# Splitting the next x in token layout and transposing it by DMA instead of on TensorE

### What does this kernel compute?

```python
# mixer, on layernorm(x); x is (8, 1024, 256), M = 4, TOPK = 2
gate_logits = einsum('bsd,dm->bsm', x, gate_W)
top_vals, top_idx = top_k(gate_logits, TOPK);  weights = softmax(top_vals)
g = einsum('bsd,mde->mbse', x, Wg) + bg      # v with Wv, d with Wd
x_scan = sigmoid(g) * tanh(v);  a = 0.001 + 0.998 * sigmoid(d)
h = linear_scan(x_scan, a)                   # h_t = a_t * h_(t-1) + x_t along the tokens
comb = sum(one_hot(top_idx, M) * weights[..., None], axis=-2)
mixed = einsum('bsm,mbsd->bsd', comb, h)
x = x + layernorm(mixed)
# expert, on layernorm(x): E = 8, H = 64
z = layernorm(x, ln_g, ln_b);  z_bn = batchnorm(mean(z, axis=1))
probs = softmax(z_bn @ Wr + br);  idx = argmax(probs)
h = relu(z @ W_down[idx] + b_down[idx])
y = (h @ W_up[idx] + b_up[idx]) * probs[idx]
x = x + layernorm(y)
```

### Which lines change?

For batches 1 to 7, ScalarE writes the normalised x straight as float16 in token layout (the high part), GpSimd computes the same rows in float32, VectorE subtracts the one from the other (the low part), and SyncE transposes each part with one DMA from SBUF to SBUF. Batch 0 still goes through TensorE. The 16 transposes at bank 12 are gone; what followed them in the schedule moves one bank later.

```diff
+        x_feat = sb("x_feat", [P, 2, 2, T, KT, P], F16)
+        x_tok = sb("x_tok", [P, 2, T, D], F16)
+        normed_x = sb("normed_x", [P, T, D])
...
+            def turn_x(b):
+
+                for half, split in ((0, xh_split), (1, xl_split)):
+                    sp.wait_ge(split, b.n)
+                    if half == 0:
+                        sp.wait_ge(main_filled, EVAC * b.n - EVAC + 1)
+                    sp.sem_inc(turn_begun, 1)
+                    sp.dma_start_transpose(x_feat[:, b.par, half].rearrange("p t k j -> p (t k) j"),
+                                           x_tok[:, half].rearrange("p t d -> p (t d)")).then_inc(x_fed, 16)
...
-                sp.wait_ge(x_normed, C * b.n)
+                sp.wait_ge(x_plain, b.n - 1)
                 load_x(b)
...
+                turn_x(Batch(2 * j + r + 1, 1 - r % 2, False))
                 load_expert(back)
...
+            def plain_x(nx):
+
+                pool.wait_ge(x_scaled, done(nx))
+                pool.sem_inc(plain_begun, 1)
+                for t in range(T):
+                    ins = pool.tensor_scalar(normed_x[:, t], x_in[:, nx.par, t], mul_by["x"][:, t:t + 1],
+                                             shift["x"][:, t:t + 1], ALU.mult, ALU.add)
+                ins.then_inc(x_plain, 1)
...
                 fold_x(nx)
+                plain_x(nx)
                 if pv:
                     power("a", a_root_in, a_root, pv)
...
             def normalise_x(nx, ts):
-                normalise("x", x_in[:, nx.par], x_scaled, x_normed, nx, ts)
+                for t in ts:
+                    act.wait_ge(x_scaled, done(nx))
+                    ins = act.activation(x_tok[:, 0, t], x_in[:, nx.par, t], ACT.Identity, bias=shift["x"][:, t:t + 1],
+                                         scale=mul_by["x"][:, t:t + 1])
+                if ts[-1] == T - 1:
+                    ins.then_inc(xh_split, 1)
...
-                    if i in (HIGH_X, HIGH_X + 1):
-                        high_x(nx, i - HIGH_X)
...
+            def split_x(nx):
+
+                dve.wait_ge(x_plain, nx.n)
+                dve.wait_ge(xh_split, nx.n)
+                for c in range(C):
+                    ins = dve.tensor_tensor(x_tok[:, 1, span(c)], normed_x[:, span(c)], x_tok[:, 0, span(c)],
+                                            ALU.subtract)
+                ins.then_inc(xl_split, 1)
...
                 scale_t(pv)
-                low_x(nx)
+                split_x(nx)
                 scan(bt, pcs[2])
...
+                if i == 0 and not first:
+                    pe.wait_ge(x_fed, 32 * bt.n)
...
                         finish_h(bt, pv, i)
-                        if i == 12:
-                            for c in range(C):
-                                pe.wait_ge(combined, summed_up(pv, 3, c))
-                                turn_x(nx, c)
-                        if i in (22, 24):
-                            c = (i - 22) // 2
-                            low_x_done(nx, c)
+                        if i in (23, 25):
+                            c = (i - 23) // 2
+                            pe.wait_ge(combined, summed_up(pv, 3, c))
                             turn_u(pv, c)
```

More of the change, by code:

```diff
@@ L92, in mixer_kernel @@
         normed = sb("normed", [P, T, D])
-        xh = sb("xh", [P, 2, KT, S], F16)
-        xl = sb("xl", [P, 2, KT, S], F16)
+        x_feat = sb("x_feat", [P, 2, 2, T, KT, P], F16)
+        x_tok = sb("x_tok", [P, 2, T, D], F16)
+        normed_x = sb("normed_x", [P, T, D])
         u_split = sb("u_split", [P, 2, KT, S], F16)
@@ L180, in mixer_kernel @@
         xh_ready, xl_ready = sem("xh_ready"), sem("xl_ready")
+        x_plain, xh_split, xl_split, x_fed = sem("x_plain"), sem("xh_split"), sem("xl_split"), sem("x_fed")
+        plain_begun, turn_begun = sem("plain_begun"), sem("turn_begun")
         gates_done, mix_link, margin_ready = sem("gates_done"), sem("mix_link"), sem("margin_ready")
@@ L280, in states, with feat @@
             return hid[:, pc.q % 4, tokens(None) if pc.c is None else chunk(pc.q // 4 % 2)]
+        def feat(half, b, k, c):
+            return x_feat[:, b.par, half, span(c), k, :]
         def t_rows(b):
@@ L393, in _ @@
             load_x(Batch(1, 1, False))
+            turn_x(Batch(1, 1, False))
             prefetch_x(Batch(2, 0, False))
@@ L512, in high_x @@
                         act.wait_ge(x_turned, KT * C * nx.n + KT * cc + k + 1)
-                        act.activation(xh[:, nx.par, k, chunk(cc)], ps_aux[:, KT * cc + k], ACT.Copy
-                                       ).then_inc(xh_ready, 1)
+                        act.activation(feat(0, nx, k, cc), ps_aux[:, KT * cc + k].rearrange("p (t j) -> p t j", j=P),
+                                       ACT.Copy).then_inc(xh_ready, 1)
             def shares(nx):
@@ L607, in run @@
             def run(bt, nx, pv):
[L608 to L611, removed]
+                NORM_X, MIX = (7, 29) if pv else (29, 25)
                 for i, bank in enumerate(banks(bt)):
                     if pv:
[L614 to L618, removed]
+                        if 20 <= i < 24:
+                            normalise_t(pv, pair(i, 20))
+                        if i in (24, 25):
+                            high_u(pv, i - 24)
+                        if i == 26:
                             shares(bt)
-                        if i == 27:
+                        if i == 28:
                             router_sigmoids(pv)
-                        if i == 33:
+                        if i == 34:
                             for c in range(C):
                                 hidden_part(pv, c)
-                        if i in (33, 34):
-                            high_h(pv, i - 33)
+                        if i in (34, 35):
+                            high_h(pv, i - 34)
                     elif i == 8:
@@ L763, in low_x @@
                         dve.wait_ge(xh_ready, KT * C * nx.n + KT * cc + k + 1)
-                        dve.tensor_tensor(xl[:, nx.par, k, chunk(cc)], ps_aux[:, KT * cc + k],
-                                          xh[:, nx.par, k, chunk(cc)], ALU.subtract).then_inc(xl_ready, 1)
+                        dve.tensor_tensor(feat(1, nx, k, cc), ps_aux[:, KT * cc + k].rearrange("p (t j) -> p t j", j=P),
+                                          feat(0, nx, k, cc), ALU.subtract).then_inc(xl_ready, 1)
+            def split_x(nx):
[5 more added lines that the diff above has]
+                ins.then_inc(xl_split, 1)
             def rank_mixers(nx):
@@ L1165, in turn_x, with gates @@
                 turn_rows(x_turned, c)
-            def gates(nx):
-                pe.wait_ge(xh_ready, KT * C * (nx.n + 1))
-                pe.wait_ge(xl_ready, KT * C * (nx.n + 1))
+            def gates(nx, first=False):
+                if first:
+                    pe.wait_ge(xh_ready, KT * C)
+                    pe.wait_ge(xl_ready, KT * C)
+                else:
+                    pe.wait_ge(x_fed, 32 * nx.n)
                 for t in range(T):
@@ L1173, in gates @@
                     for k in range(KT):
-                        for v in (xh, xl):
-                            ins = pe.matmul(ps_gates[:, t].rearrange("p a m -> p (a m)"), v[:, nx.par, k, tile(t)],
+                        for half in range(2):
+                            ins = pe.matmul(ps_gates[:, t].rearrange("p a m -> p (a m)"), x_feat[:, nx.par, half, t, k],
                                             gw[:, k].rearrange("p a m -> p (a m)"),
@@ L1184, in product @@
                 m, half = divmod(pc.plane, KT)
-                if pc.plane == 0 and kind == GATE:
-                    pe.wait_ge(xh_ready, KT * C * bt.n + KT * (c + 1))
-                    pe.wait_ge(xl_ready, KT * C * bt.n + KT * (c + 1))
+                if first and pc.plane == 0 and kind == GATE:
+                    pe.wait_ge(xh_ready, KT * (c + 1))
+                    pe.wait_ge(xl_ready, KT * (c + 1))
+                if i == 0 and not first:
+                    pe.wait_ge(x_fed, 32 * bt.n)
                 if first and half == 0 and c == 0:
@@ L1194, in product @@
                 for k in range(KT):
-                    for w, v in ((w_hi, xh), (w_lo, xh), (w_hi, xl)):
+                    for w, low in ((w_hi, 0), (w_lo, 0), (w_hi, 1)):
                         ins = pe.matmul(ps_main[:, i % BANKS], w[:, 3 * m + kind, k, half * P:(half + 1) * P],
-                                        v[:, bt.par, k, chunk(c)], start=(n == 0), stop=(n == 3 * KT - 1))
+                                        feat(low, bt, k, c), start=(n == 0), stop=(n == 3 * KT - 1))
                         n += 1
@@ L1264, in finish_h @@
                     if i == 0:
-                        low_x_done(bt, c)
+                        pe.wait_ge(combined, summed_up(pv, 1, c))
                         pe.wait_ge(y_used, done(pv, c))
@@ L1281, in run @@
                             pe.wait_ge(gw_lo_ready, 1)
```

(12 more changed lines are left out.)

### Where does the old version spend its time?

The page is one execution under the profiler, slowest core; times in us unless marked ns, Lnnn a source line. Parts: engine busy times, 40 slices in busy tenths (PEclk is TensorE's granted clock), DMA queues, the critical chain, the costliest instruction groups (busy, mean ns, idle before and its releaser), DMA issues. The chain is left out here.

```text
span 723.5 us, 11397 instructions
## 1 busy us (share of the span) xinstructions
PE 648.0 (90%) x3569; PEld 347.4 (48%) x3569; DVE 601.2 (83%) x1338; ACT 460.2 (64%) x819; POOL 118.4 (16%) x182
## 2 busy tenths in 40 slices
PE   3999989999999999999999999999999997698323
PEld 2455545555545555555545545455555554444211
DVE  7674999889997989889987989879988998677666
ACT  3748638875787558865887558854877566566203
POOL 2010032004310152006110241005200211001001
PEclk9989999999999999999999999999999999989655
DMA  8600130021202030101102030203000000000003
GB/s 228 182 1 0 59 117 1 1 69 40 79 1 70 3 119 2 41 30 64 55 1 70 5 118 1 70 1 117 2 0 12 31 30 0 12 0 1 0 25 103
DMA packets 34596, 31.87 MB, mean 44 GB/s; under 512 B 5814, under 2 KB 34522, under 8 KB 34522
## 3 DMA queue, kind: packets, MB, share of 16 engines
q1 hardware_dynamic: 34524, 31.00, 13.7%
HBM read 21.03 MB, written 8.39 MB: 41 GB/s over the span
## 5 line engine op out<-in xcount | busy, mean ns | idle before, releaser
L1196 PE MATMUL ps_main<-xh,w_hi 128*128 128x512 f16 x768 | 295.0, 384 | 4.8 <-ACT decay_s L535 3.3
L1196 PE MATMUL ps_main<-xh,w_lo 128*128 128x512 f16 x768 | 295.0, 384 | 0.0
L1196 PE MATMUL ps_main<-xl,w_hi 128*128 128x512 f16 x768 | 294.7, 384 | 0.0
L806 DVE TENSOR_TENSOR_SCAN hid<-decay_s,value_s 128x1024 f32<-128x1024 f32 (+1 forms) x64 | 138.1, 2158 | 6.7 <-DVE value_s L830 1.7
L535 ACT ACTIVATE value_s<-ps_main,vecs 128x512 f32<-128x512 f32 x128 | 88.7, 693 | 71.9 <-PE ps_main L1196 71.9
L535 ACT ACTIVATE decay_s<-ps_main,vecs 128x512 f32<-128x512 f32 x128 | 88.5, 691 | 65.0 <-PE ps_main L1196 60.5
L535 ACT ACTIVATE gate_s<-ps_main,vecs 128x512 f32<-128x512 f32 x128 | 88.0, 688 | 54.4 <-PE ps_main L1196 50.6
L1196 PEld LDWEIGHTS ps_main<-xl,w_hi 128*128 128x128 f16 x768 | 76.0, 99 | 93.1 <-issue 4.3
L1196 PEld LDWEIGHTS ps_main<-xh,w_hi 128*128 128x128 f16 x768 | 76.3, 99 | 91.1 <-ACT decay_s L535 4.3
L1196 PEld LDWEIGHTS ps_main<-xh,w_lo 128*128 128x128 f16 x768 | 75.9, 99 | 84.6 <-issue 3.8
L830 DVE TENSOR_TENSOR value_s<-gate_s,value_s 128x1024 f32<-128x1024 f32 (+1 forms) x72 | 79.2, 1100 | 16.8 <-ACT value_s L535 16.5
(11 more groups left out here) (162 smaller groups left out, 635.2 us busy)
## 6 DMA issues: line engine op xcount, KB each, us to landing
x_in<-in_L_attn_x SPq DMA_DIRECT2D x16, 512.0 KB, 4.4
resid<-in_L_attn_x SPq DMA_DIRECT2D x7, 1024.0 KB, 5.2
out<-resid SPq DMA_DIRECT2D x7, 1024.0 KB, 4.5
expert<-experts SPq DMA_DIRECT2D x8, 192.5 KB, 2.2
w_stage<-in_L_attn_Wg SPq DMA_DIRECT2D x4, 256.0 KB, 3.5
w_stage<-in_L_attn_Wd SPq DMA_DIRECT2D x4, 256.0 KB, 4.4
w_stage<-in_L_attn_Wv SPq DMA_DIRECT2D x4, 256.0 KB, 4.9
u_split<-in_L_ffn_W_down SPq DMA_DIRECT2D x4, 256.0 KB
```

The source lines that it names most:

```text
L806: dve.tensor_tensor_scan(states(pc), staged(decay_s, pc, pc.c), staged(value_s, pc, pc.c), start, ALU.mult, ALU.add).then_inc(scanned, 1)
L1196: ins = pe.matmul(ps_main[:, i % BANKS], w[:, 3 * m + kind, k, half * P:(half + 1) * P], v[:, bt.par, k, chunk(c)], start=(n == 0), stop=( ...
```

### How long did it take before?

| what | value |
|---|---|
| median of 3 runs | 722.65 us (722.2 to 724.97) |
| profiled execution, its own time | 725.28 us |
| its span, first to last instruction | 723.5 us |
| mean granted TensorE clock | 0.952 |
| TensorE busy (weight loads apart) | 648.0 us, 90% |
| VectorE busy | 601.2 us, 83% |
| ScalarE busy | 460.2 us, 64% |
| GpSimd busy | 118.4 us, 16% |

### What happened to the run time?

Change in run time: -1.3%.

The changed kernel takes 715.01 us (713.24 to 715.06, 4 runs) against 723.81 us for the kernel before in the same comparison: ratio 0.9872, 95% interval 0.9841 to 0.9904, about 9 us less. The profiled execution's span is 713.1 us against 723.5.

The account below looks back on a forecast made before the run. The prediction took TensorE to bound the loop: 112 transposes removed at 273 ns are 30.6 us, of which about three quarters, 23 us, would come off 722.65 us, giving 699 us, with a range of 688 to 719.

Parts of the forecast that it names:

- The price of a transpose: On TensorE: 16 transposes of a batch at 273 ns each, 4.4 us a batch, 30.6 us over seven batches.
- All of it lies on the engine that bounds the loop: In the loop: the 30.6 us taken off TensorE all count; if the period followed fully, 722.65 would become 692 us.
- Little of the added work lies on that path: GpSimd's rows, 3.9 us a batch, VectorE's subtractions, about equal, and two 512 KB DMAs would hardly hold TensorE back.
- A quarter taken off because VectorE is a near second: In the loop: VectorE's 71 us a batch against TensorE's 76 leaves about three quarters of 30.6 us, 23 us.
- The way to a slower kernel: At the expert's first matmul: DMAs of about 22 us delay its weights, about 760 us; chance of slower 0.12.

### Why the forecast of 699 us had the direction right and the size wrong

The main cause, first: the change gave 9 us (ratio 0.9872) because it took 1.75 us of a batch off TensorE and at the same time put TensorE's wait for the normalised rows of u (the input of the expert part) one bank, that is six products, later. A batch that does not stand behind the start or the jump of the loop went from 79.0 to 78.0 us. With the transposes by DMA and the banks as before it stayed at 79.0 us (the kernel's ratio was 0.9957, 3 us); with the transposes left on TensorE and only the banks moved it took 78.5 us (ratio 0.9943, 4 us). Over the six batches of the loop that lie between the router's matmuls of batch 1 and of batch 7, which took 481.0 us before and 472.2 us after, this makes 5.8 of the 8.8 us (0.97 us a batch); the other 3 us are open, as the end of this part says.

That the time came out inside the forecast's range of 688 to 719 us is in part luck: with the transposes moved to the DMA and the banks left where they were, which is all that the forecast reckoned with, the kernel took 720.9 us.

- **The price of a transpose: the term that was mis-sized.** The forecast took 273 ns for each of 112 transposes, 30.6 us in all. That is the duration of one record, and TensorE overlaps them. In the kernel before the 16 of a batch keep the products waiting for 1.75 us, 109 ns each, so seven batches hold at most 12.2 us. The measured times agree: in the changed kernel, with transposes added whose output nobody reads, going from 16 to 64 of them in a batch took the time from 716.9 to 752.5 us, 35.6 us for 336 of them or 106 ns each. The number could have been had before, from busy time over count, 125 ns each, in the group's row of 250 to 420 us of the kernel before (count, then busy us and mean ns):

```profile
L1159 PE MATMUL ps_aux<-ident,normed 128*128 128x128 f32 x64 | 8.0, 273 | 0.8 <-ACT normed L571 0.8
```

The Trainium skill's page Perfetto Trace Analysis, section Identifying the Most-Contended Engine, says that the matmuls' busy share is no good measure of how close a kernel is to the engine's limit, because they are pipelined; this trace agrees, with 72.5 to 73.7 us busy of every 75 before the change and 72.8 to 73.2 after it, without the transposes and in a shorter loop.

- **"All of it lies on the engine that bounds the loop": wrong for the place where the transposes stood.** Between bank 12, where they stood, and bank 22, where the expert part began, TensorE was ahead of its input. With the transposes simply left out of the kernel before, the six loop batches became shorter by only 2.2 us of the 10.5 us that had been freed; the wait for ScalarE's rows of u at bank 22 rose from 1.9 to 7.7 us, and 2.5 us of a wait for its rows of x came at bank 12. With the transposes by DMA at the old banks the wait for the rows of u rose from 1.9 to 12.3 us. What holds those rows is, as the timeline of one batch has it, a ring: VectorE's chain (residual, statistics, second scan, the factors of u), then ScalarE's rows, then TensorE's transposes of u and the banks behind them, which feed VectorE again. No run made VectorE's chain shorter, so that part is read and not tested. A TensorE that counts as 97% busy was still waiting in that ring, 0.57 us in the batch shown.

- **The move by one bank: not counted at all.** It looked like bookkeeping. It lets TensorE compute one bank more (six products, 1.29 us) before it needs u: moved alone, the wait for ScalarE's rows fell from 1.9 us in six batches to none, and the loop from 481.0 to 476.5 us. Then TensorE's own work is the limit, and so the transposes are worth taking off: the loop goes from 476.5 to 472.2 us, against 481.0 to 478.6 us at the old banks. After the change the wait is back at 5.0 us in six batches, so the ring limits again, and most of the 1.75 us a batch goes into it: 16 transposes of a batch that nobody reads, put back into the changed kernel, cost 1.9 us in all, 3.2 us of the loop.

- **"Little of the added work lies on that path": right.** GpSimd's rows took 563 ns against the 485 ns that were reckoned, VectorE's two subtractions 1.22 us each, and each DMA landed in 4.3 us; the list of waits has none for them. With the whole preparation of the next x behind its statistics left out the kernel took 710.5 us, so the preparation, old work and new, cost some 4.5 us.

- **A quarter taken off because VectorE is a near second: the right neighbour, too small a discount.** The forecast set VectorE's 71 us of a batch against TensorE's 76 and kept 23 of the 30.6 us (722.65 less 23 is 699.7, written as 699). VectorE is in the ring, but its share of busy time does not tell how much comes back; the wait that follows the removed work does. With the preparation of x left out VectorE had two subtractions of 1.22 us less to do in a batch, and the six batches went only from 472.2 to 470.3 us.

- **The way to a slower kernel, a DMA transpose of some 22 us, did not happen.** The page Advanced Engine Details and Errata of the Trainium skill, section X-Bar Transpose (TRN2), says that such DMAs are as fast as plain ones; this trace agrees, with 4.3 us for a transpose of 512 KB and for a load of 512 KB.

What stays open is the 3 us of the loop's 8.8 that fell in the batches behind the loop's start and its jump back. Two things went there that the forecast did not have, and no run tested the cause of either.

- Behind the jump, in a row of transposes of the states, the kernels with 16 transposes at bank 12 show stalls on TensorE of 0.9 to 1.5 us that the profile puts to nothing (2.1 us in the six batches before, 2.9 with the banks alone moved, 1.9 with unread transposes added). The changed kernel shows none, the kernel before without its transposes 0.6 us. Each of the six longer ones ended 1.2 to 1.4 us after a load of 16 KB on an instruction queue had landed (in the kernel before at 256.2 us, and TensorE went on at 257.4), so they may be waits for TensorE's own instructions; loads of that size land behind the jump in the kernels without such stalls too.
- The lower clock cost the loop before 1.7 us, in its first batch, and the changed kernel nothing. It came within 2 us after a wait of 1.5 us on TensorE there, of 1.7 us in the kernel before without its transposes and of 2.0 us with the transposes by DMA at the old banks; but a wait of 1.7 us in the changed kernel and waits of 2.1 and 2.3 us at the old banks were not followed by it.

The kernel with the banks moved and the transposes on TensorE (719.9 us) and the changed kernel with unread transposes put back (716.9 us) do the same work on TensorE and have the same period within 0.03 us in the batches that are clear of the jump. Their ratios, 0.9943 and 0.9903, have intervals that just touch; 1.1 us of the difference lies in the batches behind the start and the jump, the rest outside the six batches, and neither was followed up. Banks later still were not tried.

### What carries over to other kernels?

Price what leaves TensorE by the gap that it makes between the starts of its neighbours (109 ns a transpose here), or more roughly by a group's busy time over its count (125 ns), and not by the duration of one instruction (273 ns). Then look for the next wait behind it in the order of that engine: if there is one, the time that is freed goes into it first, as all of the 1.75 us a batch did here at the old banks, however full the engine looks. A step that only moves a wait in a fixed schedule is a change of its own and needs its own term in the sum, and run alone it may prove worth as much as the work that was removed.

### What did the runs show of the hardware?

A DMA transpose of 128 x 2048 float16 values from SBUF to SBUF landed in 4.3 us (4.3 to 5.2, 14 of them), the same as a plain load of 512 KB from HBM, though the number of DMA packets in the kernel rose from 34,596 to 63,712. A float32 transpose of 128x128 lasts 273 ns and is followed by the next after 109 ns. A row of 32 one-column matmuls was followed by products at the lower clock level; in 10 us around it the granted clock was 0.66 in one kernel and 0.83 in another that does the same work there, a difference of 1.7 us.
